# One plan for the first layer, keys and values made during routing, and routed rows gathered in groups

**Profiler page.** One profiled execution on the slowest core, in us unless ns is written; L12 is line 12 of the kernel. 1 busy time (PEld: TensorE's weight loads), 2 busy tenths in 40 slices (PEclk: granted clock), 3 DMA queues, 4 the chain that ended last, 5 costly groups with the idle time before them and its releaser, 6 DMA issues.

```text
span 1726.7 us, 29452 instructions
## 1 busy us (share of the span) xinstructions
PE 1510.1 (87%) x11160; PEld 1370.5 (79%) x11160; DVE 713.0 (41%) x1436; ACT 546.5 (32%) x997; POOL 629.4 (36%) x999
## 2 busy tenths in 40 slices
PE   6789877993699999959999999989199999999994
PEld 6578855882699999848888888878199999999993
DVE  2458327555122212355777676677511111111113
ACT  3222122120222222126665755524022222222220
POOL 2010100113544444363556455344234444444440
PEclk9789978996799999969999999979599999999997
DMA  9210011005877765200000000000302402042004
GB/s 330 99 49 1 14 54 39 10 13 179 313 260 257 257 199 183 76 18 1 1 10 7 5 4 5 1 1 22 155 19 97 165 24 96 21 165 95 21 15 152
DMA packets 84691, 148.35 MB, mean 86 GB/s; under 512 B 32251, under 2 KB 67520, under 8 KB 77571
## 3 DMA queue, kind: packets, MB, share of 16 engines
q0 software_dynamic: 32256, 98.11, 16.6%
q1 hardware_dynamic: 52354, 49.15, 8.7%
HBM read 237.19 MB, written 32.15 MB: 156 GB/s over the span
## 4 chain that ended last, share of the span: by engine, by line
PE 74%; DVE 11%; DMA 5%; issue 4%; POOL 3%; ACT 2%; DVEq 0%; SPq 0%; POOLq 0%; ACTq 0%
PE banks L2057 17%; PE banks L1770 13%; PE banks L2066 8%; PE banks L1778 6%; PE banks L1937 6%; PE banks L1761 3%; PE banks L1923 3%; PE banks L1897 2%; PE banks L1955 2%; PE banks L1910 2%; PE banks L1986 2%; DVE mx L1205 1%; PE banks L1879 1%; POOL xn L848 1%; PE banks L1975 1%
## 5 line engine op out<-in xcount | busy, mean ns | idle before, releaser
L2057 PE MATMUL banks<-x_inT,w_in 128*128 128x128 f32 x2560 | 293.0, 277 | 0.8 <-DMA w_in<-w_in,load_now 0.7
L2057 PEld LDWEIGHTS banks<-x_inT,w_in 128*128 128x128 f32 x2560 | 289.7, 193 | 2.1 <-DMA w_in<-w_in,load_now 0.9
L1770 PE MATMUL banks<-xnT,w_in 128*128 128x128 f32 x1536 | 175.7, 277 | 0.0
L1770 PEld LDWEIGHTS banks<-xnT,w_in 128*128 128x128 f32 x1536 | 174.0, 193 | 0.4
L1582 DVE TENSOR_TENSOR hid<-banks,act 128x512 f32<-128x512 f32 x80 | 55.4, 692 | 282.7 <-ACT act L1137 282.7
L2066 PE MATMUL banks<-w_out,hid 128*128 128x256 f32 x640 | 141.4, 379 | 0.0
L910 ACT ACTIVATE xnT<-banks 128x256 f32<-128x256 f32 x208 | 74.3, 385 | 197.1 <-PE banks L1661 128.3
L910 ACT ACTIVATE probsT<-banks 128x512 f32<-128x512 f32 (+4 forms) x210 | 99.4, 502 | 106.7 <-PE banks L1725 52.1
L2066 PEld LDWEIGHTS banks<-w_out,hid 128*128 128x128 f32 x640 | 120.1, 190 | 15.5
L848 POOL TENSOR_SCALAR xn<-x_all,mean_var,rstd 128x256 f32<-128x256 f32 x96 | 127.9, 1332 | 10.1
L764 POOL TENSOR_SCALAR rstd<-mean_var 128x1 f32<-128x1 f32 x32 | 7.0, 220 | 315.5 <-DVE mean_var L1170 315.4
(11 more groups left out here) (265 smaller groups left out, 2593.2 us busy)
## 6 DMA issues: line engine op xcount, KB each, us to landing
sorted_dram<-zeros SPq DMA_DIRECT2D x6, 1024.0 KB, 10.2
xn<-sorted_dram SPq DMA_DIRECT2D x48, 128.0 KB, 4.6
y_dram<-qT SPq DMA_DIRECT2D x48, 128.0 KB, 3.0
xn_dram<-xn POOLq DMA_DIRECT2D x32, 128.0 KB, 2.0
rows<-y_dram SPq DMA_DIRECT2D x8, 512.0 KB, 7.3
rel_dram<-rel_q SPq DMA_DIRECT2D x2, 1632.0 KB, 6.2
band_dram<-rel_q SPq DMA_DIRECT2D x2, 1264.0 KB, 4.4
x_all<-x SPq DMA_DIRECT2D x2, 1024.0 KB, 9.6
```

The source lines that it names most:

```text
L1770: last = mm(ps[s][:, a, f * P:f * P + P], w[:, kc, f * P:f * P + P], xnT[s][:, kc, :], start=kc == 0, stop=kc == KC - 1)
L2057: last = mm(ps[2 * s + 1 - n][:, a, f * BLK:(f + 1) * BLK], w_in3[s][:, a, kc, at:at + P], x_inT[s][:, kc, :], start=kc == 0, stop=kc == K ...
```

**Old kernel.**

| what | us |
|---|---|
| time before, median of 3 runs | 1723.74 (1718.49 to 1730.4) |
| the profiled execution's own time | 1728.34 |
| its span in the profile | 1726.7 |

**Computes.**

```python
# layer 0: attention with relative positions (rel_k, rel_v act on a band of distances), then
# a shared SwiGLU plus one routed expert of 32 per row
x = x + _L0_xattn_ref(_layernorm(x), ctx, Wq, Wk, Wv, ..., Wo, bo, rel_k, rel_v, alpha, beta)
x = x + _L0_ffn_ref(_layernorm(x), gate_w, shared_gate_w, ..., routed_down_w)
#   topk_ids = argmax(x @ gate_w); xs = x * sigmoid(topk_val)
#   sorted_x = xs[argsort(topk_ids)]; d = swiglu of each expert's rows
#   return shared_out + d[inverse order]
# layer 1: attention with 16 heads of 16, then a low-rank feed-forward block
x = x + _L1_xattn_ref(_layernorm(x), ctx, ctx, Wq, Wk, Wv, Wo, bq, bk, bv, bo)
x = x + _L1_ffn_ref(_layernorm(x), U1, V1, b1, U2, V2, b2)
# layers 2 and 3 follow, each with attention to the same ctx
```

**Modification.** Three things. Layer 0's loop over batches goes: both `prep` steps run first, one after the other, into two `vo0` buffers, and one plan of four rounds orders the 16 tiles. Layer 1 to 3's keys and values are made after the ranks of the routing and ahead of the first expert block, and the small work on DVE that went with them (quantised weights, `k_bd`) goes behind the first expert pass. POOL gathers 8 tiles of routed rows, in groups of four with a semaphore each, before layer 1, and the other 8 one by one, each after the first norm of a tile of layer 1; DVE adds a tile just before its statistics, and the last 8 ahead of the softmax of tile 0 in layer 2.

```diff
@@ plan
-                if step in ("rel", "band") and (s or r):
+                if step in ("rel", "band") and (s or r % ROUNDS):
...
-PASSES = (B, NB0 // STREAMS, 1, NB3 // MS3)
+PASSES = (1, NB0 // STREAMS, 1, NB3 // MS3)
-PLAN = {STEPS1: plan(STEPS1, ROUNDS)}
+PLAN = {STEPS1: plan(STEPS1, B * ROUNDS)}
...
-        vo0 = keep("vo0", [P, NCH, D])
+        vo0 = [keep("vo0_0", [P, NCH, D])]
...
+        vo0.append(keep("vo0_1", [P, NCH, D]))
...
+        routed_rows = rows0[0:8] + [later_rows[n // 4][:, n % 4, :] for n in range(8)]
@@ POOL
-            for tl in range(NT):
-                gather(rows0[tl], 0, tl, gathered)
+            for tl in range(FLOW2):
+                gather(routed_rows[tl], 0, tl, gathered[tl // 4])
...
                     nc.gpsimd.tensor_scalar(xn[s][:], x_all[:, tl, :], mean_var[s][:, 0:1], rstd[s][:, 0:1],
                                             ALU.subtract, ALU.mult).then_inc(xn2[s].sem, 1)
+                    if k == 1 and tl < FLOW2:
+                        gather(routed_rows[tl + FLOW2], 0, tl + FLOW2, gathered[(tl + FLOW2) // 4])
@@ DVE
                 dve.wait_ge(kq_sb, 11)
+                if b:
+                    dve.wait_ge(prep_ps.sem, prep_ps.at(0, 0, 3 * b))
...
-            with dve.Fori(0, B) as b:
-                link.enter(b, DVE_LINKS1)
+            for b in range(B):
                 prep(b)
-                for f, s, r in order(STEPS1, dict(engine=DV, ...)):
-                    f(s, r)
-                for s in range(STREAMS):
-                    dve.wait_ge(streams[s].xn_stored, 16 * (b * ROUNDS + ROUNDS))
-            link.leave(B)
+            b = 0
+            for f, s, r in order(STEPS1, dict(engine=DV, ...)):
+                f(s, r)
+            for s in range(STREAMS):
+                dve.wait_ge(streams[s].xn_stored, 16 * B * ROUNDS)
...
-            expert_pass(0, True)
-            with dve.Fori(1, PASSES[1]) as i:
-                expert_pass(i, False)
             dve.wait_ge(loaded["p2"], 16 * P2_LOADS)
...
+            for b in range(B):
+                dve.wait_ge(kv_ps, 2 + b)
+                ...  # v_bd <- banks * slot_mask, four pieces
+                last.then_inc(kv_sb, 1)
+            expert_pass(0, True)
             ...  # quantised rhs, diag
-            for b in range(B):
-                dve.wait_ge(kv_ps, 2 + b)
-                ...
-            dve.wait_ge(gathered, 16 * NT)
-            for tl in range(NT):
-                last = nc.vector.tensor_tensor(x_all[:, tl, :], rows0[tl], x_all[:, tl, :], ALU.add)
-            link(last)
             ...  # k_bd
+            with dve.Fori(1, PASSES[1]) as i:
+                expert_pass(i, False)
+            def add_routed(tl):
+                return nc.vector.tensor_tensor(x_all[:, tl, :], routed_rows[tl], x_all[:, tl, :], ALU.add)
...
+                    if k == 1 and tl < FLOW2:          # in stats2
+                        dve.wait_ge(gathered[tl // 4], 16 * 4)
+                        link(add_routed(tl))
...
+                    if l == 2 and tl == 0:             # in soft
+                        for g in (2, 3):
+                            dve.wait_ge(gathered[g], 16 * 4)
+                        for n in range(FLOW2, NT):
+                            last = add_routed(n)
+                        link(last)
@@ PE
-            with pe.Fori(0, B) as b:
+            for b in range(B):
                 prep(b)
-                for f, s, r in order(STEPS1, dict(engine=PE, ...)):
-                    f(s, r)
+            b = 0
+            for f, s, r in order(STEPS1, dict(engine=PE, ...)):
+                f(s, r)
...
             ranks(E0, 1)
+            pe.wait_ge(loaded["p2"], 16 * P2_LOADS)
+            pe.wait_ge(rep_ready, 1)
+            for l in LAYERS:
+                ...  # keys of layer l into kv_bank(4 + l)
+            values_of(0, range(NCH - 1, NCH))
+            values_of(1, range(NCH - 1, NCH)).then_inc(kv_ps, 1)
+            values_of(0, range(NCH - 1)).then_inc(kv_ps, 1)
+            pe.wait_ge(kv_sb, 2)
+            values_of(1, range(NCH - 1)).then_inc(kv_ps, 1)
+            pe.wait_ge(kv_sb, 3)
             pe.wait_ge(routed, 1)
             with pe.Fori(0, PASSES[1]) as i:
                 ...  # expert blocks
-            ...  # keys and values of layers 1 to 3
```

More of the change, by code:

```diff
@@ L413, in build @@
         moe_start = offset[0]
-        k_bd = keep("k_bd", [P, B, len(LAYERS), KC, 2 * J])
-        v_bd = keep("v_bd", [P, B, NCH, len(LAYERS), SLOTS * VW])
+        x_qT = [keep(f"x_qT{s}", [P, D], BF16) for s in range(FLOW2)]
+        later_rows = [sb("later_rows1", [P, 4, D], F32, moe_start)[0]]
         for s in range(STREAMS, FLOW2):
@@ L429, in build @@
             scale.append(keep(f"scale{s}", [P, 2]))
+        later_rows.insert(0, sb("later_rows0", [P, 4, D], F32, offset[0])[0])
+        x_q = [keep(f"x_q{s}", [P, D], BF16) for s in range(FLOW2)]
         assert offset[0] <= phase_start + 4 * (KC * B * (REPS + len(LAYERS)) * J + len(LAYERS) * 2 * KC * D)
@@ L483, in __init__ @@
                 of = list(LANE2.values()).count(s)
-                self.aggr, self.rstd = count("aggr", 4, 0, 6 * of, 0), count("rstd", 4, 0, 2 * of, 0)
-                self.xn, self.xn_stored = count("xn", 4, 0, 6 * of, 0), sem(f"xn_stored{s}")
-                self.xnT_ps, self.xnT = count("xnT_ps", 4, 1, 0, 1), count("xnT", 4, 1, 0, 1)
+                self.aggr, self.rstd = count("aggr", 8, 0, 6 * of, 0), count("rstd", 8, 0, 2 * of, 0)
+                self.xn, self.xn_stored = count("xn", 8, 0, 6 * of, 0), sem(f"xn_stored{s}")
+                self.xnT_ps, self.xnT = count("xnT_ps", 8, 1, 0, 1), count("xnT", 8, 1, 0, 1)
                 if first:
[L489 to L498, removed]
+                    self.q_ps, self.q = count("q_ps", 12, 0, 0, 0), count("q", 12, 0, 0, 0)
+                self.s_ps = count("s_ps", 16, 0, 0, 0)
+                self.p_sub, self.p_exp = count("p_sub", 16, 0, 0, 0), count("p_exp", 8, 0, 3 * of, 0)
+                self.pT_ps, self.pT = count("pT_ps", 12, 0, 0, 0), count("pT", 12, 0, 0, 0)
+                self.o = count("o", 4, 0, 0, 0)
+                self.f_ps, self.f, self.fm = count("f_ps", 4, 1, 0, 2), count("f", 4, 1, 0, 2), count("fm", 4, 1, of, 2)
+                self.y_ps, self.x_new = count("y_ps", 8, 1, 0, 1), count("x_new", 8, 1, 0, 1, start=1)
                 self.in_loaded, self.out_loaded, self.rows_loaded, self.y_out = (
@@ L517, in build @@
         kv_ps, kv_sb, k_built = sem("kv_ps"), sem("kv_sb"), sem("k_built")
-        scattered, gathered, rep_ready = sem("scattered"), sem("gathered"), sem("rep_ready")
+        scattered, gathered, rep_ready = sem("scattered"), [sem(f"gathered{g}") for g in range(4)], sem("rep_ready")
         gathered3 = [streams[g].rows_loaded for g in range(GROUPS)]
@@ L562, in kv_bank, with v_psum @@
             return banks[:, n, :]
+        def v_psum(b, k):
+            cols = len(LAYERS) * SLOTS * ATT
+            if k == NCH - 1:
+                return kv_bank(5 + b)[:, KC * B * J:KC * B * J + cols]
+            return kv_bank((1, 3, 4)[k // 3])[:, k % 3 * cols:(k % 3 + 1) * cols]
         def order2(engine, own):
@@ L646, in _ @@
                              zeros[:].unsqueeze(1).to_broadcast([P, 8, D])).then_inc(zero_out, 16)
-            with sp.Fori(0, B) as b:
+            for b in range(B):
                 s0 = streams[0]
-                sp.wait_ge(s0.q.sem, s0.q.at(0, b, 5))
+                sp.wait_ge(s0.q.sem, s0.q.at(0, 0, 6 * b + 5))
                 sp.dma_start(rel_dram[0:P * H * EXT].rearrange("(p n) -> p n", p=P),
@@ L663, in _ @@
             for s in range(STREAMS):
-                sp.wait_ge(streams[s].x_new.sem, streams[s].x_new.at(0, B - 1, 4))
+                sp.wait_ge(streams[s].x_new.sem, streams[s].x_new.at(0, 0, 4 * B))
             for s in range(STREAMS):
@@ L778, in xn_store @@
                 pool.dma_start(xn0_dram[bass.ds(tile(b, s, r) * P, P), :], xn[s][:]).then_inc(st.xn_stored, 16)
-            with pool.Fori(0, B) as b:
-                link.enter(b, POOL_LINKS1)
-                for f, s, r in order(STEPS1, dict(engine=PO, stats1=ln1, stats2=ln2, apply2=xn_store)):
-                    f(s, r)
-            link.leave(B)
+            b = 0
+            for f, s, r in order(STEPS1, dict(engine=PO, stats1=ln1, stats2=ln2, apply2=xn_store)):
+                f(s, r)
             def scatter(row, n, tl):
@@ L1020, in gate_act @@
                 nc.scalar.activation(hid[s][:, 0, :], ps[s][:, 0, :], ACT.Silu).then_inc(st.f.sem, 1)
-            with act.Fori(0, B) as b:
+            for b in range(B):
                 prep(b)
-                for f, s, r in order(STEPS1, dict(engine=AC, apply1=xnT1, rel=rel_scores, half0=exp0, half1=exp1,
-                                                  pT0=pT0, pT1=pT1,
-                                                  band=band_T, apply2=xnT2, gate_up=gate_tanh)):
-                    f(s, r)
+            b = 0
```

(95 more changed lines are left out.)

79 lines of the change are left out of this document (24 added, 55 removed).

**After the run.** The kernel now needs 1.1% less time.

| what | before | after |
|---|---|---|
| median, us | 1727.07 (1718.49 to 1734.65, 4 runs) | 1709.17 (1702.74 to 1712.25, 4 runs) |
| span in the profile, us | 1726.7 | 1708.6 |
| ratio, 95% interval | | 0.989, 0.9855 to 0.9925 |

What follows compares the result with a forecast made beforehand. The prediction took PE to set the pace of nearly every stage. Layer 0 18, minus 1 for keys and values, plus 15 net between experts and layer 1 (18 less 3) gave 32 us saved: 1692 us, range 1673 to 1713.

Steps and rivals of the forecast that it cites:

- Layer 0: One plan for both batches in layer 0 was to save 18 us: 5 at the batch change, 13 in refilling streams.
- The seam between the batches: In layer 0, the 19.0 us of drain and prep between batch 0 and batch 1 was to go.
- the second prep at the start: At the start of layer 0, batch 1's prep, hidden by nothing, was to cost 14 us.
- The filling of the streams with batch 1: In layer 0, batch 1 no longer refills empty streams: 13 of 28 us were counted as saved.
- Keys and values during routing: They fit PE's idle time during routing; late weights and a cold clock may delay the first expert block by 1 us.
- Gathers, adds and `k_bd`: Between experts and layer 1: 10 us saved by eight fewer gathers, 5.1 on adds, about 3 on `k_bd` and small work; 18.
- gathers that delay norms: On POOL while layer 1 fills, late gathers hold up norms: 3 us taken back.
- should simply shift: The work after layer 1's fill, bound by PE in fixed order, was to move earlier with no further gain or loss.

**Why the prediction came near the result, and which step of it failed.**

The forecast was 1692 us, 32 saved; measured were 1709.17 us, 17.9 saved. The direction was right, and the time lies inside the stated range of 1673 to 1713 us, near its upper end. The forecast saving is 1.8 times the measured one. It would be further off if the errors of the steps had one sign: read in the trace, two steps promised 22 us too much (5 in layer 0, 17 in layers 1 to 3) and two promised 8 too little (4.7 and 3.6, both below). That these partly cancel is luck.

The main cause of the outcome: one plan for layer 0 gives most of the gain, and the head start from the other two parts is nearly all given back in layers 1 to 3. The lead, which is how much earlier an instruction runs than the same one in the kernel before, was 38.1 us at the first matmul of layer 1 and 18.1 us at the end. With the layer 0 part alone (one plan, both preps at the start) the kernel took 1712.58 us against 1726.78, a ratio of 0.9898 (0.9865 to 0.9930). With keys and values moved as well, but gathers and adds all ahead of layer 1, it took 1712.08 us. With the whole change it took 1709.17, a ratio of 0.989 (0.9855 to 0.9925). The intervals of these three overlap, so what the last two parts leave at the end is not told from nothing. The leads are read from one profile of each kernel.

Layer 0, forecast 18 us, measured 12.8 in the trace. The seam between the batches gave 18.9 us and the second prep at the start took 12.8 back; both were close to the forecast. The filling of the streams with batch 1 was to give 13 us and gave 6.6. The place was named rightly and its price was too low: the relative scores go through ACT and DRAM, the plan does not know the trip, and engines that work in order stand still with it. DVE waited 11.9 us for ACT and 6.2 us for the rows from DRAM, and PE was idle for 16.9 of 60 us. With the relative scores and band of that one tile left out, PE was idle for 1.8 us of the same stretch and layer 0 ended 28.6 us earlier (one run), of which PE's own work explains about 11 by an estimate from its rows. What the trips alone cost, apart from the work of ACT and DVE on these scores, was not separated.

Keys and values during routing, forecast 1 us lost: from the end of layer 0 the lead grew by 2.3 us up to the first expert matmul and by 1.4 more up to the last, 3.7 in all. But this is not all theirs. With the layer 0 part alone it grew by 2.7 us up to the first expert matmul, from 11.0 to 13.7, and then fell by 0.7. So keys and values pushed the first expert block back by 0.4 us in this profile, and by 0.7 to 0.9 in those of the four other kernels that have them early, close to the forecast, and the expert blocks then ran 2.1 us quicker than with the layer 0 part alone; the forecast had no term for that. They fitted into the idle time, as argued. PE came to the experts at full clock: its first 128 matmuls took 14.5 us at a granted clock of 1.00, and 15.9 us at 0.90 in the kernel before. The Trainium skill, "TensorE: Matmul & The Clock Gate", part 1, says that the array runs at 1.2 GHz after idling and at 2.4 GHz after steady work; this trace agrees.

Gathers, adds and `k_bd`, forecast 18 us less ahead of layer 1, measured 21.6: from the last expert matmul to the first of layer 1 it was 16.4 us, not 37.9. This step was right and slightly low; 2.3 of the 21.6 us are there with the layer 0 part alone too, where it was 35.6 us.

The step that failed is the next one: "I take back 3 for gathers that delay norms", and "what follows is bound by PE in fixed order and should simply shift". Not 3 but 20 us were given back, the lead falling from 38.1 to 18.1 us, in three places. (A norm here is POOL's last step of a layer norm; there are 96 of them in layers 1 to 3, in the same order in every kernel.)

- The late gathers stood between the first norms of layer 1 on POOL, which had no gap there. They cost 9.6 us by the eighth norm. With all eight issued in a gap of POOL a little later, that loss vanished (lead 38.2 us at the eighth norm, not 28.6), and the kernel took 1702.97 us, a ratio of 0.9849 (0.9805 to 0.9893), which overlaps that of the changed kernel. The profile of the kernel before already showed POOL without a pause for its first eight norms, and 9 us of idle time two norms later.
- The eight late adds in one lump went with a loss of 4.6 us between the ninth norm and the sixteenth. They kept DVE for 2.95 us ahead of a softmax that PE needed, and PE's wait grew from 1.30 to 3.64 us. Behind such a gap the clock fell: the next 16 matmuls took 2.62 us in the changed kernel and 3.67 in the one with the gathers moved, against 1.96.
- Elsewhere in layers 1 to 3 PE ran at half clock for longer, with the same instructions in the same order. From the ninth norm to the last, the kernel before and the one with layer 0 alone changed took 436.0 us each, with 30.9 and 31.1 us at half clock; the changed kernel took 448.2 with 58.3. Where gathers and adds were all put ahead of layer 1, it was 444.1 with 47.9, though neither late gather nor late add was there. Over the last six norms the lead fell by 2.7 to 4.3 us in all five kernels with keys and values made early, and not at all with layer 0 alone changed. Keys and values alone were not moved in any run. Why the clock falls in one kernel and not in another, in the attention of layer 3 where both do the same work behind the same short wait of 0.61 us, stays open.

The first two places are shown by mending both: with the late gathers in POOL's gap and the late adds by twos, the kernel took 1692.0 us against 1724.82, a ratio of 0.9803 (0.9781 to 0.9826), and 34.2 us of lead reached the end, 16.1 more than in the changed kernel. Some 9.4 of these are the gathers' by the eighth norm and 2.4 the lump's by the sixteenth. Another 6.1, of which 1.7 make up for a smaller lead at the start of layer 1, came behind all of the moved work, where PE spent less time at half clock (37.4 us of the stretch from the ninth norm to the last, not 58.3); what brought that is not shown. With the lump alone taken away, and the gathers left between the norms, nothing was gained (1711.8 us), though the trace shows a loss of 1.0 us instead of 4.6 over the stretch concerned.

"Should simply shift" held in one kernel: with only layer 0 changed, the lead stayed between 14.9 and 15.5 us at every norm from the fourth to the last. It did not hold in the other kernel that put nothing into layers 1 to 3, the one with all gathers and adds ahead of them: there the lead fell from 22.5 to 16.5 us, by the clock.

**What to carry to other kernels.**

Work moved off the critical path lands on some engine's queue, and what it costs there is read from that engine's rows at the exact place: POOL was busy for 36% of the span before, but had no gap in the first eight norms, and 9 us of idle time two norms later. Follow a change by its lead over the kernel before at fixed milestones, not by the span: the lead here was 38 us at the start of layer 1 and 18 at the end, which told at once where to look. And look at the steps that a fixed order made from estimated times does not know or knows badly: here the relative scores of one tile, with turns on ACT and a trip through DRAM, kept open a gap in which PE was idle for 16.9 of 60 us, and without them it was 1.8.

**What the runs showed of the hardware.**

A short wait of PE can cost more than itself. With the late gathers moved into POOL's gap, 16 matmuls took 3.67 us behind a wait of 3.64 us; with the late adds spread as well, the same 16 took 1.96 us behind a wait of 1.30 us, as in the kernel before. The granted clock from 771 to 778 us was 0.51 in the first of these:

```profile
771.00:778.00 7.00, 6.14 (x28) 5.48 (x29) 1.42 (x4) 3.02 (x6) 2.04 (x3) 0.51 0.01 2
```

And the clock makes identical work differ from run to run: six profiles of the same layer 0 code ended it between 383.3 and 387.8 us, with 54.6 us at half clock up to there in the earliest and 68.3 in the latest, so a difference of a few us between two single traces says little unless its place is found.
